# Sixteen row scatters moved from the inverse to the first kernel's stage, and the rest there chained in two lanes

## The chip, the cores and the metric

One NeuronCore of a Trainium2 chip runs the whole program in one launch. The metric is device microseconds for one execution; the profile adds one execution taken by the hardware profiler. Engines are called PE (matmul), PEld (its weight loads), DVE (vector), ACT (scalar), POOL (GpSimd) and SP (which only issues transfers); a q behind a name is that engine's instruction queue.

## The reference

Two transformer layers over 4096 tokens of width 256. Only the second is touched here: an attention approximated by landmarks beside a mixture of experts.

```python
kernel2 = softmax(Q_l @ K_l.T)                       # 64 x 64 per head and batch, 32 of them in pairs
kernel1 = softmax(Q @ K_l.T);  kernel3 = softmax(Q_l @ K.T)
SV  = (kernel1 @ iterative_inv(kernel2)) @ (kernel3 @ V)   # six iterations
out = SV @ w_proj
# experts: each token takes 4 of 16 experts
tidx, tw = route(x, router_weight, e_bias)
y = x + out + sum_over_4(tw * mlp(expert[tidx], x)) + shared_mlp(x)
```

## The kernel before, in words

The program is a row of stages, each a block of five engine programs. A block ends with a barrier: each engine's program runs to its end, drains, and signals; the next block begins on all engines together when the last has done so. The stages that matter are, in order, kernel3 (which also ranks the experts), inverse, kernel1 and experts.

The experts stage reads token rows that stand sorted by expert in an HBM buffer, `slots`. They get there by scatters: tokens are cut into 32 tiles of 128, each token goes to four slots, so there are 4 x 32 = 128 scatters, numbered choice by choice (k = 0 to 3, 32 tiles t each). One scatter is one indirect DMA that POOL issues, 128 rows of 272 floats from the tile buffer `xrows`; behind the 256 values of each row stand a tag (token and choice) and a weight (`share`), which POOL rewrites with an iota and a copy when k advances, after waiting for all landings of the k before. `EARLY` of the 128 are issued in the inverse stage, the rest in kernel1.

**inverse.** PE, ACT and DVE iterate on 64x64 matrices six times, PE then forms `W`, and an ACT copy of `W` (L1813) is the last work of theirs. DVE first computes places and shares in between. POOL waits for the places and issues its scatters (loop at L1746 to L1758), each adding 16 to the semaphore `sent` when landed; there is no wait between two scatters. At the end POOL waits for all landings (L1759).

**kernel1.** 32 steps (16 token tiles of two batches), software-pipelined. For step n PE computes scores, DVE takes the maximum and subtracts it (`shift`), ACT takes the exponential, DVE sums and inverts (`sums`), POOL multiplies (`normalise`, L1981), PE transposes, applies `W` and `w_proj`, DVE adds the residual row `k_x` (`add`, L2083). Each of these buffers is double, and the exponential of step n waits for the normalise of step n - 2. In POOL's program each iteration issues a fixed number of scatters, `per`, and then normalises the step three behind:

```python
per = -(-(TOPK * NR - early) // N)                       # L1964
def send(n, u, s):
    for i in range(early + n * per, min(early + n * per + per, TOPK * NR)):
        k, t = i // NR, i % NR
        if t == 0:
            wait(pool, sent, 16 * (i - early))           # all sent in this stage have landed
            # iota and copy: the tags and weights of choice k
        scatter(nc, slots_dram, place[:, k, t:t + 1], xrows[:, t, :]).then_inc(sent, 16)
staggered(pool, N, DEPTH, [(0, send), (3, normalise)])   # L1983
```

With `early` = 64, N = 32: `per` = 2. At the start of kernel1 SP also issues the loads of the expert weights (some 10 MB), and behind them the first `k_x`.

Of the kernel before, what the change touches and what calls it, by code (L numbers as in the profile page):

```python
# [80 lines left out]
def wait(eng, sem, value):  # L81

    if not (isinstance(value, int) and value <= 0):
        eng.wait_ge(sem, value)
# [1580 lines left out]
def scatter(nc, dst, index, src):  # L1665
    return nc.gpsimd.indirect_dma_start(out=dst, out_offset=bass.IndirectOffsetOnAxis(ap=index.bitcast(U32), axis=0), in_=src,  # L1666
                                        in_offset=None)


def inverse(nc, KTb, Vb, VTb, tbd, W, comb, rank, picked, place, share, owner, rows_dram, xrows, slots_dram, early, TOPK, NPR, ITERS,  # L1670
# [7 lines left out]
    sem = lambda name: nc.alloc_semaphore(name=name)  # L1678
# [6 lines left out]
    NR, E = comb.shape[1], comb.shape[2]  # L1685
# [13 lines left out]
    placef = sb("r_placef", [P, TOPK, NR])  # L1699
    before = sb("r_before", [1, NT, E])  # L1700
    ownerf = sb("r_ownerf", [1, NT])
    consts, counted, taken, place_ok, share_ok, tag_ok, sent = (
        sem(f"r_{n}") for n in ("consts", "counted", "taken", "place_ok", "share_ok", "tag_ok", "sent"))
    chain_p = sem("r_chain_p")
    pm = ps("i_pm", [P, 2 * NG, 4 * P])
    pq = pm[:, :, 0:4 * M].rearrange("p b (k m) -> p b k m", m=M)
# [4 lines left out]
    with nc.Block() as block:  # L1711

        @block.sync
        def _(sp):
            for i in range(2):
                half = slice(i * NR // 2, (i + 1) * NR // 2)
                sp.dma_start(xrows[:, half, 0:C], rows_dram.rearrange("(n p) c -> p n c", p=P)[:, half]).then_inc(rows_in[i], 16)

        @block.gpsimd
        def _(pool):  # L1720
            nc.gpsimd.memset(eye[:], 0.0).then_inc(id0, 1)
            for h in range(2):
                pool.wait_ge(id0, h + 1)
                nc.gpsimd.affine_select(out=eye[:], in_=eye[:], compare_op=ALU.not_equal, fill=1.0, base=-h * M,
                                        pattern=[[-1, M]], channel_multiplier=1).then_inc(id0, 1)
            pool.wait_ge(id0, 3)
            for i, v in enumerate((7.0, 15.0, 13.0)):
                nc.gpsimd.tensor_scalar(eyes[:, i, :], eye[:], v, None, ALU.mult).then_inc(eye_ok, 1)
            step = Steps(pool, chain_p)

            step(nc.gpsimd.memset(below[:], 1.0))
            step(nc.gpsimd.affine_select(out=below[:], in_=below[:], compare_op=ALU.is_gt, fill=0.0, base=0,
                                         pattern=[[1, P]], channel_multiplier=-1))
            step(nc.gpsimd.memset(ones[:], 1.0))
            step(nc.gpsimd.memset(one_e[:], 1.0))
            step(nc.gpsimd.memset(keep[:], 1.0))
            step(nc.gpsimd.memset(keep[:, :, 0:1], 0.0))
            step(nc.gpsimd.iota(fours[:], pattern=[[P, NR]], base=0, channel_multiplier=0))
            step(nc.gpsimd.iota(tiles_i[:], pattern=[[1, NT]], base=0, channel_multiplier=0))
            step(nc.gpsimd.tensor_copy(steps_[:], fours[:]))  # L1740
            nc.gpsimd.tensor_copy(tiles_f[:], tiles_i[:]).then_inc(consts, 1)

            nc.gpsimd.memset(xrows[:, :, C:], 0.0).then_inc(tag_ok, 1)
            pool.wait_ge(place_ok, 1)
            pool.wait_ge(tag_ok, 1)
            for k in range(-(-early // NR)):  # L1746

                if k:
                    pool.wait_ge(sent, 16 * k * NR)
                nc.gpsimd.iota(xrows[:].bitcast(I32)[:, :, C:C + 1], pattern=[[P * TOPK, NR], [1, 1]], base=k,  # L1750
                               channel_multiplier=TOPK).then_inc(tag_ok, 1)
                pool.wait_ge(share_ok, k + 1)
                nc.gpsimd.tensor_copy(xrows[:, :, C + 1:C + 2], share[:, k].unsqueeze(2)).then_inc(tag_ok, 1)
                pool.wait_ge(tag_ok, 2 * k + 3)
                for t in range(min(NR, early - k * NR)):
                    if k == 0 and t % (NR // 2) == 0:
                        pool.wait_ge(rows_in[t // (NR // 2)], 16)
                    scatter(nc, slots_dram, place[:, k, t:t + 1], xrows[:, t, :]).then_inc(sent, 16)  # L1758
            pool.wait_ge(sent, 16 * early)  # L1759

        @block.tensor
        def _(pe):
# [615 lines left out]
def two_layers(nc, x, Wq, bq, Wk, bk, Wv, bv, gamma, beta, Wr, br, W1, b1, W2, b2, w_qkv, w_proj, router_wT, e_bias,  # L2378
# [38 lines left out]
    with nc.cleanup_on_exit():  # L2417
        with ExitStack() as layer:
            place = layer.enter_context(nc.sbuf_tensor("place", [P, TOP_K, N // P], I32))
            share = layer.enter_context(nc.sbuf_tensor("share", [P, TOP_K, N // P], F32))  # L2420
            owner = layer.enter_context(nc.sbuf_tensor("owner", [1, NSLOT], I32))
            EARLY = 64
            with ExitStack() as lm:
                sb = lambda name, shape: lm.enter_context(nc.sbuf_tensor(name, shape, F32))
                QT = sb("QT", [P, B * C // P, T])
                KS = sb("KS", [P, B * C // P, M])
                W = sb("W", [P, NPR, 32])
                xrows = sb("x_rows", [P, N // P, XW])
                KT = xrows[:].rearrange("p n c -> p (n c)")[:, 0:B * C // P * T].rearrange("p (a t) -> p a t", t=T)
                with ExitStack() as k23:  # L2430
                    s2 = lambda name, shape: k23.enter_context(nc.sbuf_tensor(name, shape, F32))
                    comb = s2("comb", [P, N // P, E])
                    rank = s2("r_rank", [P, 2, N // P, E])
                    picked = k23.enter_context(nc.sbuf_tensor("r_picked", [P, N // P, E], BF16))
                    tbd = s2("tbd", [P, NPR, 32])
                    k2T, inv, invT = (s2(n, [P, NPR, P]) for n in ("k2T", "inv", "invT"))
                    stacked = [a[:].rearrange("p n c -> p (n c)")[:, 0:NPR * M].rearrange("p (n m) -> p n m", m=M) for a in (k2T, inv, invT)]
                    with ExitStack() as kv:
                        s3 = lambda name, shape: kv.enter_context(nc.sbuf_tensor(name, shape, F32))
                        V1 = s3("V1", [P, B, NPR // B, T // P, 32])  # L2440
                        QL, KL = (s3(n, [P, B * C // P, M]) for n in ("QL", "KL"))
                        qbd = s3("qbd", [P, NPR, P])
                        with ExitStack() as c:
                            join_and_project(nc, flat(x), xn, att, ffn, gamma, beta, x1, rows_dram, turned, w_qkv, router_wT, QT, KT, V1,
                                             QL, KL, comb, (k2T, inv, invT, qbd), B, T, C, M, c)
                        with ExitStack() as c:
                            k2 = c.enter_context(nc.sbuf_tensor("k2", [P, NPR, P], F32))
                            landmarks(nc, QL, KL, qbd, KS, k2, *stacked, T, M, DA, NPR, c)
                        with ExitStack() as c:
                            kernel3(nc, qbd, KT, V1[:].rearrange("p b q t e -> p (b q) t e"), tbd, e_bias, comb, rank, picked, GROUPS,  # L2450
                                    TOP_GROUPS, TOP_K, SCALE, T, M, NPR, c)
                    with ExitStack() as c:
                        inverse(nc, *stacked, tbd, W, comb, rank, picked, place, share, owner, rows_dram, xrows, slots, EARLY, TOP_K, NPR, ITERS, c)

                gu, d, w_in, load = expert_weights(nc, gate_w, up_w, down_w, sh_gate_w, sh_up_w, sh_down_w, C, I, E, NSH, lm)
                with ExitStack() as c:
                    kernel1(nc, QT, KS, W, w_proj, x1, load, place, share, xrows, slots, EARLY, B, T, C, M, DA, c)
                with ExitStack() as c:
                    experts(nc, turned, gu, d, w_in, owner, xrows, QT, slots, parts, flat(out), N, C, I, E, NSH, TOP_K, c)
# [37 lines left out]
```

## Time and profile before

| | us |
|---|---|
| median of 3 runs (2301.22 to 2304.65) | 2303.95 |
| the profiled execution, whole | 2305.66 |
| its span in the trace | 2303.9 |
| inverse, from first POOL instruction to the next stage's | 1689.8 to 1808.9 |
| kernel1, in the same way | 1808.9 to 1966.0 |

The profile is of one execution; the times in it are microseconds from the start of its span. An engine's busy time leaves out issuing, waiting and draining. A timeline row gives start, duration, engine, line, operation and, in brackets, how long the engine had idled before it and what ended that; a mean granted clock (PEclk) of 1.00 is 2.4 GHz and 0.50 is 1.2 GHz.

### The profile page before, as it was taken

How to read it: one execution, taken by the hardware profiler on the slowest of the kernel's cores; microseconds unless marked ns; L12 is line 12 of the kernel's file. 1: busy time of each engine (PE TensorE's matmuls, PEld its weight loads, DVE VectorE, ACT ScalarE, POOL GpSimd, SP SyncE). 2: the span in 40 equal slices, each digit the busy share in tenths (PEclk: the TensorE clock that was granted, in tenths of full speed). 3: DMA queues.
4: the chain of work that ended last, by engine and by line, in shares of the span. 5: the costliest groups of instructions: out<-in, count | busy, mean ns of one | idle time of the engine just before them, and what ended most of it. 6: DMA issues, size and time to landing. Idle time of an engine off the chain costs nothing. (4 is left out here: it accounts for less than half of the span.)

```text
span 2303.9 us, 36613 instructions
## 1 busy us (share of the span) xinstructions
PE 1922.4 (83%) x12990; PEld 1022.3 (44%) x12991; DVE 1577.0 (68%) x3804; ACT 1004.9 (44%) x1905; POOL 534.7 (23%) x580
## 2 busy tenths in 40 slices
PE   0999778999999999999999507958858588999998
PEld 0565412333333333333333105634448465788864
DVE  7985687878787878788780099637655499344446
ACT  3564301666666666666667501214523255323210
POOL 1432320000000000000000032011127688466620
PEclk9999855999999999999999858969989799999999
DMA  2476577011110202020200255200022622555555
GB/s 89 150 241 222 168 248 248 1 55 30 37 48 22 64 9 76 2 84 1 84 1 11 70 189 188 92 1 1 1 96 103 209 91 89 161 186 186 185 205 201
DMA packets 160180, 238.71 MB, mean 104 GB/s; under 512 B 17762, under 2 KB 131298, under 8 KB 158338
## 3 DMA queue, kind: packets, MB, share of 16 engines
q1 hardware_dynamic: 128418, 162.81, 22.6%
q0 software_dynamic: 18912, 60.97, 7.3%
q10 hardware_dynamic: 12672, 12.58, 1.6%
q8 instruction: 108, 1.77, 0.3%
q14 instruction: 70, 0.57, 0.1%
HBM read 116.10 MB, written 119.82 MB: 102 GB/s over the span
## 5 line engine op out<-in xcount | busy, mean ns | idle before, releaser
L960 ACT ACTIVATE c_prob<-c_pst 128x512 f32<-128x512 f32 (+1 forms) x1152 | 586.5, 577 | 431.6 <-PE c_pst L915 225.1
L989 DVE TENSOR_REDUCE c_mx<-c_pf 128x1 f32<-128x512 f32 x768 | 499.0, 685 | 44.9 <-PE c_pf L890 43.0
L890 PE MATMUL c_pf<-c_ka,c_qa 97*128 97x512 bf16 (+3 forms) x1280 | 444.6, 375 | 66.5 <-DMA c_ka<-s_kbias 25.6
L915 PE MATMUL c_pst<-c_qa,c_ka 100*128 100x512 bf16 (+3 forms) x1280 | 418.6, 352 | 15.2 <-ACT c_prob L960 5.4
L931 PE MATMUL c_po<-c_prob,c_vh 128*32 128x512 f32 (+3 forms) x2560 | 290.1, 539 | 0.0
L986 DVE CUSTOM_DVE_ANT_0 c_spare<-c_pf,c_cut 128x128 f32<-128x128 f32 (+3 forms) x512 | 241.0, 484 | 67.7 <-PE c_pf L890 67.3
L890 PEld LDWEIGHTS c_pf<-c_ka,c_qa 97*128 97x128 bf16 x1280 | 124.2, 98 | 312.8 <-DVE c_mx L989 166.2
L915 PEld LDWEIGHTS c_pst<-c_qa,c_ka 100*128 100x128 bf16 x1280 | 123.7, 98 | 283.9 <-ACT c_prob L960 206.4
L875 POOL DMA_DIRECT2D s_att<-c_att x8 | 4.3, 538 | 929.4 <-DVE c_att L1023 929.4
L1666 POOL DMA_INDIRECT s_parts<-x_yr,x_tags x144 | 140.8, 978 | 85.0 <-DVE x_yr L2334 62.2
L1666 POOL DMA_INDIRECT s_slots<-x_rows,place x128 | 128.7, 1005 | 35.4 <-issue 27.6
L2221 PE MATMUL x_ps<-x_gu,x_xs 128*128 x576 | 136.8, 380 | 0.0
L2319 DVE TENSOR_TENSOR x_h<-x_ps,x_sg 128x256 f32<-128x256 f32 x72 | 30.6, 425 | 141.6 <-ACT x_sg L2290 141.6
L2221 PEld LDWEIGHTS x_ps<-x_gu,x_xs 128*128 128x128 f32 x576 | 104.4, 191 | 11.3
L919 PE MATMUL c_pst<-c_negk,c_idb 128*128 128x128 bf16 x512 | 99.2, 223 | 0.0
L1011 DVE COPY c_osb<-c_po 128x512 f32<-128x512 f32 x32 | 21.9, 686 | 102.2 <-PE c_po L931 102.2
L931 PEld LDWEIGHTS c_po<-c_prob,c_vh 128*32 128x32 f32 x2560 | 54.9, 108 | 74.9 <-issue 49.6
L1189 PE MATMUL d_pT<-d_ident,qbd 128*128 128x128 f32 x64 | 12.8, 366 | 86.8 <-DVE qbd L1258 86.8
L1491 PE MATMUL t_p<-x_rows,t_qst 128*128 128x512 f32 x128 | 65.8, 662 | 16.9 <-POOL t_qst L1474 8.3
L2283 ACT COPY x_xs<-x_ps 128x512 f32<-128x512 f32 x72 | 42.2, 587 | 84.4 <-PE x_ps L2210 84.3
L2242 PE MATMUL x_ps<-x_d,x_hT 128*128 x288 | 74.1, 380 | 0.0
L2045 ACT ACTIVATE k_e<-k_d 128x1024 f32<-128x1024 f32 x32 | 33.9, 1058 | 85.7 <-POOL k_en L1981 51.8
(338 smaller groups left out, 3019.3 us busy)
## 6 DMA issues: line engine op xcount, KB each, us to landing
s_slots<-c_zero POOLq DMA_DIRECT2D x6, 3264.0 KB, 12.6
x_xr<-s_slots SPq DMA_DIRECT2D x72, 272.0 KB, 2.8
x_rows<-s_parts SPq DMA_DIRECT2D x8, 2048.0 KB, 8.6
c_qa<-s_qs SPq DMA_DIRECT2D x32, 384.0 KB
c_ka<-s_ks SPq DMA_DIRECT2D x32, 384.0 KB
s_vs<-b_va SPq DMA_DIRECT2D x32, 256.0 KB, 3.7
c_vh<-s_vs SPq DMA_DIRECT2D x8, 1024.0 KB, 13.7
s_qs<-b_parts SPq DMA_DIRECT2D x16, 384.0 KB, 3.2
```

Of the source, the lines that this page charges most:

```text
L890: nc.tensor.matmul(pf[:, i % NF, 0:kn], qa[0:R0, s, hh, qt * P:(qt + 1) * P], ka[0:R0, s, hh, k0:k0 + kn], start=True, stop=True).then_inc ...
L915: mm = nc.tensor.matmul(pst[:, u % NS, at:at + qn], ka[0:R1, s, hh, kt * P:(kt + 1) * P], qa[0:R1, s, hh, qb * QB + q0:qb * QB + q0 + qn], ...
L919: mm = nc.tensor.matmul(pst[:, u % NS, at:at + P], idb[:], negk[:], start=False, stop=True)
L931: mm = nc.tensor.matmul(po[HV * h:HV * h + HV, q0:q0 + qn], vh[:, s, kt, h, :], prob[:, a % NP, h, at:at + qn], start=(kt == 0), stop=(a i ...
L960: nc.scalar.activation(prob[:, g % NP, hh, 0:w], pst[:, u % NS, 0:w], ACT.Exp).then_inc(exp_ok, 1)
L986: nc.vector.tensor_tensor_reduce(spare[:, j % 2, 0:kn], pf[:, a % NF, 0:kn], cut[:, W1 - kn:], 1.0, 0.0, ALU.add, ALU.max, mx[:, fh, qt, p ...
L989: nc.vector.tensor_reduce(mx[:, fh, qt, part:part + 1], pf[:, a % NF, 0:kn], AX.X, ALU.max).then_inc(max_ok, 1)
L1491: mm = nc.tensor.matmul(p3[:, i * HT // 2:(i + 1) * HT // 2], qst[:, r % 2], KT[:, bass.ds(bm, 1), i * HT // 2:(i + 1) * HT // 2][:, 0], s ...
L1666: return nc.gpsimd.indirect_dma_start(out=dst, out_offset=bass.IndirectOffsetOnAxis(ap=index.bitcast(U32), axis=0), in_=src, in_offset=None)
L2221: mm = nc.tensor.matmul(pgu[:, m % 2, i, :], xs[:, m % 2, i, k, :], gu[:, k, bass.ds(e, 1), :].rearrange("p o n -> p (o n)"), start=(k == ...
L2242: mm = nc.tensor.matmul(pyr[:, m % 2, i, :], hT[:, m % 2, i, :], d[:, bass.ds(e, 1), :].rearrange("p o n -> p (o n)"), start=True, stop=True)
L2283: nc.scalar.copy(xs[:, n % 2], pT[:, n % 2]).then_inc(xs_ok, 1)
```

## The change

`EARLY` falls from 64 to 48. The scatters of the inverse stage get two semaphores in turn (two lanes): scatter n waits until scatter n - 2 has landed before it is issued. The text of kernel1 is as before; with `early` = 48 its `per` becomes 3 and it issues 80 scatters. Since 48 is one and a half times 32, the tags of k = 1 are written in the inverse and used for 16 scatters more in kernel1.

```diff
-    consts, counted, taken, place_ok, share_ok, tag_ok, sent = (
-        sem(f"r_{n}") for n in ("consts", "counted", "taken", "place_ok", "share_ok", "tag_ok", "sent"))
+    consts, counted, taken, place_ok, share_ok, tag_ok = (
+        sem(f"r_{n}") for n in ("consts", "counted", "taken", "place_ok", "share_ok", "tag_ok"))
+    sent = [sem(f"r_sent{i}") for i in range(2)]
...
                 if k:
-                    pool.wait_ge(sent, 16 * k * NR)
+                    for i in range(2):
+                        pool.wait_ge(sent[i], 16 * k * NR // 2)
...
-                    scatter(nc, slots_dram, place[:, k, t:t + 1], xrows[:, t, :]).then_inc(sent, 16)
-            pool.wait_ge(sent, 16 * early)
+                    n = k * NR + t
+
+                    wait(pool, sent[n % 2], 16 * (n // 2))
+                    scatter(nc, slots_dram, place[:, k, t:t + 1], xrows[:, t, :]).then_inc(sent[n % 2], 16)
+            for i in range(2):
+                pool.wait_ge(sent[i], 16 * early // 2)
...
-            EARLY = 64
+            EARLY = 48
```

## Rows read from the trace of the kernel before

**Rows 1.** The end of the inverse's block, by its line: queue instructions, duration ns, start.

```profile
L1711 ACTq DRAIN  x1: 14/14/14, 1798.5 to 1798.5; - x1
...
L1711 POOLq COMPARE_BRANCH  x1: 33/33/33, 1803.2 to 1803.2; - x1
L1711 POOLq DRAIN  x1: 5291/5291/5291, 1803.4 to 1803.4; - x1
```

**Rows 2.** Timeline, all engines, around that end.

```profile
1797.71 0.59 ACT L1813 COPY W<-i_pm 128x512 f32<-128x512 f32 x1 [2.15 <-PE i_pm L1799]
...
1800.79 0.97 POOL L1666 DMA_INDIRECT s_slots<-x_rows,place  x1 [0.30 <-issue]
...
1808.93 0.21 POOL L41 MEMSET k_ident<- 128x128 f32 x1 [7.17 <-POOLq L1711]
```

**Rows 3.** Timeline of POOL in the inverse.

```profile
1715.10 1.11 POOL L1666 DMA_INDIRECT s_slots<-x_rows,place  x1 [0.57 <-POOL x_rows L1753]
1716.52 0.98 POOL L1666 DMA_INDIRECT s_slots<-x_rows,place  x1 [0.30 <-issue]
...
1734.07 3.24 POOL L1666 DMA_INDIRECT s_slots<-x_rows,place  x1 [0.31 <-issue]
...
1757.88 0.96 POOL L1666 DMA_INDIRECT s_slots<-x_rows,place  x1 [0.31 <-issue]
1760.48 0.25 POOL L1750 IOTA x_rows<- 128x32 int32 x1 [1.64 <-DMA s_slots<-x_rows,place]
...
1761.20 1.01 POOL L1666 DMA_INDIRECT s_slots<-x_rows,place  x1 [0.28 <-POOL x_rows L1753]
```

**Rows 4.** The scatter's line: time from issue to landing (of the experts stage's scatters).

```profile
DMA to landing us min/median/max: 2.4/2.5/4.5
```

**Rows 5.** Timeline of POOL in kernel1.

```profile
1810.10 0.26 POOL L1971 IOTA x_rows<- 128x32 int32 x1
...
1811.25 1.13 POOL L1666 DMA_INDIRECT s_slots<-x_rows,place  x1 [0.28 <-POOL x_rows L1973]
...
1820.36 0.97 POOL L1666 DMA_INDIRECT s_slots<-x_rows,place  x1 [0.30 <-issue]
1821.35 1.92 POOL L1981 TENSOR_TENSOR k_en<-k_e,k_rs 128x1024 f32<-128x1024 f32 x1
1823.44 1.02 POOL L1666 DMA_INDIRECT s_slots<-x_rows,place  x1 [0.17 <-issue]
1824.76 0.97 POOL L1666 DMA_INDIRECT s_slots<-x_rows,place  x1 [0.30 <-issue]
1825.76 1.91 POOL L1981 TENSOR_TENSOR k_en<-k_e,k_rs 128x1024 f32<-128x1024 f32 x1
...
1844.55 1.90 POOL L1981 TENSOR_TENSOR k_en<-k_e,k_rs 128x1024 f32<-128x1024 f32 x1 [5.67 <-DVE k_rs L2076]
...
1928.30 1.91 POOL L1981 TENSOR_TENSOR k_en<-k_e,k_rs 128x1024 f32<-128x1024 f32 x1
```

**Rows 6.** Groups of kernel1 by line: busy us, mean ns, idle before and releasers.

```profile
L1981 POOL TENSOR_TENSOR k_en<-k_e,k_rs 128x1024 f32<-128x1024 f32 x32 | 61.1, 1912 | 7.7 <-DVE k_rs L2076 7.0
...
L2045 ACT ACTIVATE k_e<-k_d 128x1024 f32<-128x1024 f32 x32 | 33.9, 1058 | 85.7 <-POOL k_en L1981 51.8 <-DVE k_d L2068 33.9
```

**Rows 7.** One step of kernel1 as a window: busy us by engine, PEclk, DMA share.

```profile
1860.52:1864.90 4.38, 3.79 (x38) 2.60 (x36) 4.31 (x7) 2.23 (x4) 3.88 (x4) 1.00 0.26 94
```

**Rows 8.** Windows of 4 us at kernel1's head, same columns (PE, PEld, DVE, ACT, POOL).

```profile
1824.00:1828.00 4.00, 2.40 (x31) 1.52 (x29) 3.93 (x5) 1.49 (x2) 3.50 (x4) 1.00 1.02 323
...
1836.00:1840.00 4.00, 0.00 (x0) 0.00 (x0) 0.00 (x0) 0.00 (x0) 2.41 (x3) 0.86 0.91 313
1840.00:1844.00 4.00, 3.20 (x21) 1.99 (x22) 3.74 (x4) 0.92 (x1) 0.00 (x0) 0.50 0.13 36
```

**Rows 9.** The end of kernel1's block, by its line.

```profile
L1940 POOLq DRAIN  x1: 7266/7266/7266, 1957.2 to 1957.2; - x1
...
L1940 DVEq DRAIN  x1: 458/458/458, 1965.3 to 1965.3; - x1
```

## The prediction, made before the changed kernel was run

> **What bounds the kernel now.** I first followed the chain that ended last; it begins only in the experts stage, so I read the two stages of the change from their own views. First the end of the inverse's block. ACT, the last engine that computes there, ends at 1797.71 + 0.59 = 1798.30 [rows 2] and drains at 1798.5 [rows 1]. POOL issues its last scatter at 1800.79 [rows 2], leaves its program at 1803.2 when that has landed, and then drains for 5.29 us to 1808.7 [rows 1]; the next stage starts 0.23 us later, at 1808.93 [rows 2]. So POOL sets the end of this stage: the wait for the last landing and its drain cost 10 us in which nothing computes. The drain is no wait for data, which has landed; kernel1's block shows the same, POOL's drain ending at 1964.5, but there DVE's ends at 1965.76 and hides it [rows 9].
>
> Second, the timeline of POOL in kernel1. After the start a step is normalise, scatter, scatter: 1821.35, 1823.44, 1824.76, and the next normalise at 1825.76 [rows 5]; the period settles at 4.38 [rows 7]. Each normalise follows the end of a scatter without idle time: over the stage it waited for its input only 7.0 us, while the exponential waited 51.8 us for normalise [rows 6]. DVE is nearly as full, 4.31 of 4.38 us, and POOL counts only 3.88 [rows 7], but POOL's missing 0.5 us are the gaps of 0.17 and 0.30 us ahead of each scatter, in which its queue has nothing to wait for [rows 5]. POOL's order is the bound of kernel1, DVE is next by 0.07 us.
>
> **The inverse, part by part.** 16 scatters go, 16 x 1.28 us. The pitch of 1.28 is (1800.79 - 1761.20) / 31 [rows 2, 3]. The new waits chain scatter n to the landing of n - 2. A lane's period L is the time from issue to landing plus the dispatch of the next. The trace of before has no such wait; its nearest rows are the boundary of k = 1, where the iota starts 2.60 us after the last scatter's start [rows 3], the stage's last scatter, 1800.79 to 1803.2 [rows 1, 2], and the landings of the later scatters, 2.4 to 4.5, median 2.5 [rows 4]. Below, L cannot be under two pitches, 2.55 (then the waits cost nothing); above, 4.5. I take 2.8: the 2.60 and some 0.2 of dispatch, about the gap ahead of a scatter. Then scatter 1 starts at 1716.5 as before [rows 3], scatter 31 comes 15 L = 42.0 later, plus 2.3 for the long scatter (3.24 against 0.96), at 1760.8; the landing and the rewritten tags take 3.3 (1757.88 to 1761.20) [rows 3], so scatter 32 starts at 1764.1 and 33 at 1765.4; scatter 47 comes 7 L = 19.6 later at 1785.0; it lands at 1787.4, and the drain with its 0.2 ends at 1792.9. ACT's 1798.5 then ends the block, with 5.6 us to spare, and 0.23 later, at about 1798.75, kernel1 begins: 10.2 us earlier than at 1808.92. Behind POOL's waits stands only its own program, and in this block nobody waits for that but the barrier; the cover is PE, DVE and ACT's iteration. It is gone when 22 L exceeds 61.6 + 5.6, at L = 3.05; from there each 0.1 us of L costs 2.2.
>
> **Kernel1, part by part.** All times are counted from its start, 1808.93 in the old trace. Scatters per iteration go from 2 to 3, so 26 iterations issue three, one issues two and the last five none.
> (a) The head. POOL issues three iterations of scatters, and the fourth's, before the first normalise: 12 instead of 8, 4 x 1.28 = 5.1 more. The iota and copy fall away there: 1811.25 - 1810.10 = 1.15, less the scatter's own gap of 0.3 [rows 5], so 0.8 back. The first normalise moves from 12.4 to 16.7: +4.3. Its input was ready at about the old time, so nothing else is late.
> (b) The steps. Normalise 0 to normalise 23 are 23 periods with a third scatter each, 4.38 to 5.66: 23 x 1.28 = +29.4, less 1.3 because the last of them has two: +28.1.
> (c) The old trace has one stall inside: normalise 4 waited 5.67 us, to 1844.55, that is 35.6, for DVE, which itself waited for the first residual row behind the expert weights [rows 5]. In the new order normalise 4 is due at 44 anyway; the stall is hidden: -5.7.
> (d) Choice k = 2 now begins in the sixth iteration, not at the head, and its iota waits for the landing of the scatter issued just before, at 24.5 (1833.4 on the old clock). In the quiet inverse this wait was 1.64 us [rows 3]. Here the weights are being loaded: the DMA share is 0.91 to 1.02 until 1840 and 0.13 after [rows 8]. Lower end 1.64; upper end until 1840, 1840 - 1834.4 = 5.6. I take 4.5, nearer the loaded end, since the transfer queues there; with the tags and the gap it saves this is 4.5 + 0.4 = +4.9. What is late next is normalise 2, by the same 4.9. The change of k = 3 costs the same in both.
> The Trainium skill, "DMA: Bandwidth & Descriptors", section "Queues, rings and completion order", says that a DMA engine serves the queues that have work in turn, a packet from each. By that rule the scatter would not stand behind the whole load; an estimate that doubles the 1.64 gives 3.3 for the wait and a time 1.2 us below mine.
> (e) After normalise 23 no scatters are left, and DVE's 4.3 us a step rule: normalise 24 to the end of the stage. The old stage had the same tail at 4.38. The tail is taken as equal (1 us either way).
> Sum of kernel1: 4.3 + 28.1 - 5.7 + 4.9 = +31.6; normalise 23 starts 151.0 after the stage's start instead of 1928.30 - 1808.93 = 119.4 [rows 5]. The experts stage finds all slots written, as before, and is unchanged.
>
> **Sum.** -10.2 + 31.6 = +21.4 on the profiled span of 2303.9, that is 2325.3. That execution took 2305.66 as a whole, 0.07% above the median of 2303.95; added to the median the forecast is 2325.4. About 0.2%, 4.6 us, is what a measurement of this kernel can tell from no change.
>
> **Rivals.**
> *The landings are the new bound of the inverse.* If L lies at its upper end, 4.5, POOL ends 22 x 1.7 = 37.4 later, at 1830.3; kernel1 begins 21.6 later than before instead of 10.2 earlier: 2303.95 + 21.6 + 31.6 = 2357. For it speak the 4.5 and that I have no row of a waiting lane; against it that the median is 2.5 [rows 4] and that this stage's own two rows give 2.4 and 2.6 [rows 1 to 3]. Decides at L = 3.05; at 3.5 the gain of the inverse is just used up, 2336.
> *Only POOL's busy time counts.* If the gaps of 0.17 and 0.30 are slack that a fuller queue absorbs, a step with three scatters takes 3.88 + 0.97 = 4.85: (b) becomes 23 x 0.47 - 1.0 = 9.8, and the sum 4.3 + 9.8 - 5.7 + 4.9 - 10.2 = +3.1, 2307, no change. Against it: the 32 scatters of k = 1 in a row kept their gap of 0.30 to the last [rows 2, 3].
> *DVE is the bound of kernel1, and the third scatter is free.* The other side: the period stays 4.38, (b) is 0, and 4.3 - 5.7 + 4.9 - 10.2 = -6.7 gives 2297, faster. DVE's 4.31 of 4.38 speaks for it; it decides if POOL has room for 1.28 us in a step. Against it: normalise waited for DVE 7.0 us in the whole stage, the exponential for normalise 51.8 [rows 6].
> *The clock falls in kernel1.* PE is busy 3.79 of 4.38 now [rows 7] and would be so 3.79 of 5.66. At 1.2 GHz its work would double to 7.6 and bound the step: 1.9 more in each; over half of 27 steps +26, 2351. For it: after a stretch with PE idle the clock was 0.50 [rows 8]. Against: with PE busy 2.40 of 4 us it was granted 1.00 [rows 8], and its pauses here are under 2 us.
> The Trainium skill, "TensorE: Matmul & The Clock Gate", Part 1, says that the half rate is the default and that activity lifts it; by it this rival is the one to watch wherever PE is made to wait more, and the 1.00 at 2.40 of 4 us is what this trace sets against it.
>
> **How the numbers follow.** The forecast 0.81, the landings 0.08, the clock 0.05, busy time only 0.03, DVE 0.03. Its own range: (d) from 1.64 to 5.6 gives -2.9 to +1.1, the tail 1 each way: 2321 to 2328. Below, a third scatter at the smallest gap seen, 0.97 + 0.17, takes off 23 x 0.14 = 3.2 and with (d)'s lower end gives 2319; above, a lane at 3.5 or a block end that does not come earlier gives 2336. 2319 to 2336 leaves out the clock, DVE, busy time and the far landings, some 0.16. Slower is the forecast, the landings and the clock: 0.94; same 0.03; faster 0.03.
>
> **What would show it.** In the inverse: scatters 1.3 to 1.5 apart, POOL's drain over before ACT's at about 1798.5, kernel1 starting near 1798.8. In kernel1: twelve scatters ahead of the first normalise, a period of 5.66, one wait of 4 to 5 us before the iota of k = 2, no idle time ahead of normalise 4, PEclk 1.00, the stage some 31 us longer. A period under 5 would make the forecast wrong, and so would a block of the inverse that POOL still ends.

## The result, and the profile after

The kernel after takes 2337.98 us (median of 8 runs, 2336.10 to 2339.91) and the kernel before, run beside it, 2302.28 us (8 runs, 2300.35 to 2304.65): 1.0154 times as long, 95% interval 1.0143 to 1.0165, or +35.7 us. Forecast were +21.4 us and a range that ended at 2336.0. It is slower, as forecast, by 14 us more than forecast.

The profiled execution has a span of 2335.0 us. Its inverse begins some 5 us earlier on the trace's clock than in the old trace, before anything that was changed, so stages are compared from their own start below. (The two profiled spans differ by only 31.1 us: the stages of the change make up 35.0 of it, the stretch ahead of them -5.1 and what follows kernel1 +1.2.) The end of the inverse's block, by its line (queue instruction, duration in ns, start in us), against [rows 1]:

```profile
L1712 ACTq DRAIN  x1: 14/14/14, 1793.4 to 1793.4; - x1
...
L1712 POOLq COMPARE_BRANCH  x1: 33/33/33, 1801.3 to 1801.3; - x1
L1712 POOLq DRAIN  x1: 3989/3989/3989, 1801.4 to 1801.4; - x1
```

POOL still ends this block: ACT has drained at 1793.4, and POOL, with 16 scatters fewer, only at 1801.4 + 4.0 = 1805.4. The timeline of POOL in the inverse, against [rows 2, 3], says why:

```profile
1710.04 1.11 POOL L1666 DMA_INDIRECT s_slots<-x_rows,place  x1 [0.56 <-POOL x_rows L1755]
...
1733.55 0.96 POOL L1666 DMA_INDIRECT s_slots<-x_rows,place  x1 [0.45 <-DMA s_slots<-x_rows,place]
...
1763.78 0.96 POOL L1666 DMA_INDIRECT s_slots<-x_rows,place  x1 [2.11 <-DMA s_slots<-x_rows,place]
1765.05 0.96 POOL L1666 DMA_INDIRECT s_slots<-x_rows,place  x1 [0.30 <-issue]
1767.99 0.96 POOL L1666 DMA_INDIRECT s_slots<-x_rows,place  x1 [1.98 <-DMA s_slots<-x_rows,place]
1771.54 0.25 POOL L1752 IOTA x_rows<- 128x32 int32 x1 [2.59 <-DMA s_slots<-x_rows,place]
...
1772.30 1.01 POOL L1666 DMA_INDIRECT s_slots<-x_rows,place  x1 [0.32 <-POOL x_rows L1755]
...
1797.47 0.97 POOL L1666 DMA_INDIRECT s_slots<-x_rows,place  x1 [0.46 <-DMA s_slots<-x_rows,place]
1798.75 0.97 POOL L1666 DMA_INDIRECT s_slots<-x_rows,place  x1 [0.30 <-DMA s_slots<-x_rows,place]
1805.66 0.20 POOL L41 MEMSET k_ident<- 128x128 f32 x1 [5.93 <-POOLq L1712]
```

Most scatters come in pairs: the second follows the first by 1.27 us and waits for nothing, the next pair mostly waits 1.1 to 2.6 us for a landing. From the pair at 1763.78 to the next, at 1767.99, it is 4.21 us. Now and then, as at 1733.55, and again at the end, 1797.47 and 1798.75, the wait is only 0.3 to 0.5. The first 32 scatters span 58.0 us (to 1767.99, one long scatter of 3.06 us among them), so a lane's mean period, the time from one of its scatters to its next, is 58.0 / 31 x 2 = 3.74 us there; the last 16 span 26.45, a period of 3.53. From the first scatter to kernel1's first instruction the inverse takes 1805.66 - 1710.04 = 95.62 us, against 1808.93 - 1715.10 = 93.83 before: +1.8, where -10.2 was forecast.

The timeline of POOL in kernel1, first its head, then its end, against [rows 5]:

```profile
1807.03 1.44 POOL L1666 DMA_INDIRECT s_slots<-x_rows,place  x1 [0.15 <-issue]
1808.78 1.48 POOL L1666 DMA_INDIRECT s_slots<-x_rows,place  x1 [0.31 <-issue]
...
1822.05 0.97 POOL L1666 DMA_INDIRECT s_slots<-x_rows,place  x1 [0.30 <-issue]
1823.04 1.92 POOL L1987 TENSOR_TENSOR k_en<-k_e,k_rs 128x1024 f32<-128x1024 f32 x1
1825.13 1.01 POOL L1666 DMA_INDIRECT s_slots<-x_rows,place  x1 [0.17 <-issue]
...
1828.70 1.92 POOL L1987 TENSOR_TENSOR k_en<-k_e,k_rs 128x1024 f32<-128x1024 f32 x1
1830.79 1.02 POOL L1666 DMA_INDIRECT s_slots<-x_rows,place  x1 [0.16 <-issue]
1836.86 0.25 POOL L1977 IOTA x_rows<- 128x32 int32 x1 [5.05 <-DMA s_slots<-x_rows,place]
...
1957.81 3.76 POOL L1987 TENSOR_TENSOR k_en<-k_e,k_rs 128x1024 f32<-128x1024 f32 x2
1964.54 1.90 POOL L1987 TENSOR_TENSOR k_en<-k_e,k_rs 128x1024 f32<-128x1024 f32 x1 [2.97 <-DVE k_rs L2082]
1968.62 1.90 POOL L1987 TENSOR_TENSOR k_en<-k_e,k_rs 128x1024 f32<-128x1024 f32 x1 [2.18 <-DVE k_rs L2082]
...
1995.89 0.20 POOL L41 MEMSET x_ident<- 128x128 f32 x1 [7.18 <-POOLq L1946]
```

Twelve scatters stand ahead of the first normalise; a step is normalise and three scatters with only the gaps of 0.17 and 0.30 us between them, 1823.04 to 1828.70, 5.66 us; the iota of k = 2 waits 5.05 us for a landing; once the scatters are out (the pair at 1957.81), normalise waits for DVE, and a step takes 4.08 us (1964.54 to 1968.62). kernel1 takes 1995.89 - 1805.66 = 190.23 us against 157.04: +33.2, where +31.6 was forecast. With the inverse's +1.8 that is +35.0, and the medians' +35.7 leave 0.7 unexplained, less than the runs of one kernel differ by.

Three more views of kernel1: the groups by line (against [rows 6]), two steps as windows (against [rows 7]; us, busy us of PE, PEld, DVE, ACT and POOL, PEclk, DMA share, GB/s), and the end of its block (against [rows 9]).

```profile
L1987 POOL TENSOR_TENSOR k_en<-k_e,k_rs 128x1024 f32<-128x1024 f32 x32 | 61.0, 1910 | 14.4 <-DVE k_rs L2082 13.9
...
L2051 ACT ACTIVATE k_e<-k_d 128x1024 f32<-128x1024 f32 x32 | 33.9, 1058 | 114.8 <-POOL k_en L1987 86.0 <-DVE k_d L2074 28.8
```

```profile
1849.00:1854.65 5.65, 4.05 (x40) 2.84 (x40) 5.49 (x7) 2.37 (x4) 4.86 (x5) 1.00 0.35 119
...
1940.00:1945.65 5.65, 5.42 (x42) 3.59 (x42) 3.33 (x5) 2.53 (x4) 4.85 (x5) 0.81 0.31 100
```

```profile
L1946 POOLq DRAIN  x1: 8592/8592/8592, 1986.7 to 1986.7; - x1
...
L1946 DVEq DRAIN  x1: 458/458/458, 1994.2 to 1994.2; - x1
```

The exponential waits 86.0 us for normalise, 34 more than before: POOL's order is the bound of all steps that scatter. The 13.9 us for which normalise waits for DVE are the tail without scatters. (DVE's 5.49 us in the first window are seven operations; a step has five.) In the window at 1940 the clock is 0.81 and PE busy 5.42 of 5.65 us, and the step is no longer than at 1.00. POOL's drain now ends the block, at 1995.3, 0.6 after DVE's.

### The profile page after: what moved, and what is told of

The parts are those of the page before. It is cut to its first block and busy times, and to the rows that moved or that the text cites. A ratio compares the mean times of both kernels' runs of the same rounds, so it can differ in the third digit from the quotient of the medians.

```text
span 2335.0 us, 36617 instructions
## 1 busy us (share of the span) xinstructions
PE 1929.8 (83%) x12990; PEld 1028.2 (44%) x12991; DVE 1579.3 (68%) x3804; ACT 1005.6 (43%) x1905; POOL 533.6 (23%) x580
## 5 line engine op out<-in xcount | busy, mean ns | idle before, releaser
L2289 ACT COPY x_xs<-x_ps 128x512 f32<-128x512 f32 x72 | 42.3, 587 | 85.4 <-PE x_ps L2216 85.3
L2015 PE MATMUL k_pt<-k_ident,k_en 128*128 128x128 f32 x256 | 40.8, 310 | 40.6 <-POOL k_en L1987 40.6
```

The source lines that it names most:

```text
L2289: nc.scalar.copy(xs[:, n % 2], pT[:, n % 2]).then_inc(xs_ok, 1)
```

## Why the lanes are slow: the transfers beside them

Where do landings take long? The view of the DMA queues, over the part of the changed kernel's inverse in which the other engines still work (1772 to 1793.4) and then over the rest of the stage (1793.4 to 1801). Columns of a queue's row: packets, MB, share of 16 engines; of an issue's row: count, median us to landing.

```profile
q8 instruction: 6, 0.10, 1.8%
...
s_slots<-x_rows,place POOLq DMA_INDIRECT x12, 3.5
```

```profile
s_slots<-x_rows,place POOLq DMA_INDIRECT x5, 2.4
```

In the first stretch a queue named "instruction" moves a packet of 16 KB about every 3.6 us, and scatters land in 3.5 us; in the second that queue has no row, and they land in 2.4. These packets are program text, by the queue's name; that they are PE's is what e4 and e8 below show. So the theory that the experiments had to try: **a landing takes 2.4 us, and 3 to 4.5 when such a load of program falls into it.** Rivals were that two lanes or two semaphores in turn are slow in themselves, and that busy engines slow the transfers.

## The experiments

The expectations give the theories of the time by letters; what follows is said in words. e1 to e3 were timed together on one chip and e6 on another, each beside the kernel before.

**e1_move_only.** On the kernel before, the move without the lanes:

```diff
-            EARLY = 64
+            EARLY = 48
```

> The kernel before with EARLY = 48 and no lanes. If the moved scatters cost what the prediction worked out and the lanes are what was mis-sized, POOL is done in the inverse well ahead of ACT, the next stage begins some 0.25 us after ACT's drain (10 us earlier than before) and kernel1 is 33 us longer, as with the full change: about 2325 us, ratio 1.010. If instead the lanes cost nothing and the move alone makes the change slow, it comes out like the full change, 2338.

Measured: 2327.79 us (4 runs) against 2303.40 (7 runs), ratio 1.0103 [1.0086, 1.0120], +24.4. The end of its inverse, by its line:

```profile
L1711 POOLq DRAIN  x1: 3984/3984/3984, 1781.0 to 1781.0; - x1
...
L1711 ACTq DRAIN  x1: 14/14/14, 1797.3 to 1797.3; - x1
```

POOL has drained at 1785.0, ACT ends the block 12 us later, and kernel1 begins 85.5 us after the first scatter: -8.3 against before. kernel1 takes 189.45, +32.4. This is the course that the prediction described, without the lanes. The gain is 8.3 us and not 10.2 because ACT drains 85.3 us after the first scatter here and 83.4 in the kernel before; over the traces of this case with six iterations that time varies from 83.4 to 86.8, and why is not shown.

**e2_lanes_only.** The changed kernel with all 64 scatters in the inverse:

```diff
-            EARLY = 48
+            EARLY = 64
```

> The full change with EARLY back at 64: 64 scatters in two lanes in the inverse, kernel1 as before. Theory A (landings are slow only while PE's program is loaded by DMA, 16 KB at a time through the same engines): mean pitch 1.8 us until ACT ends, 83 us after the first scatter, then about 1.35; the inverse ends 22 us later than before, kernel1 is unchanged: about 2325 us. Theory B (two chained scatters land slowly whatever PE does): the pitch stays near 1.77 to the last scatter, the inverse ends 30 us later: about 2333 us. If the lanes cost nothing: 2302 us.

Measured: 2331.79 us against 2303.40, ratio 1.0118 [1.0101, 1.0135], +28.4. kernel1 begins 121.5 us after the first scatter, +27.7, and takes 156.12, 0.9 less than before. POOL's timeline around the end of the other engines' work (ACT drains at 1799.0):

```profile
1797.31 0.97 POOL L1666 DMA_INDIRECT s_slots<-x_rows,place  x1 [2.02 <-DMA s_slots<-x_rows,place]
...
1800.01 0.97 POOL L1666 DMA_INDIRECT s_slots<-x_rows,place  x1 [0.46 <-DMA s_slots<-x_rows,place]
...
1802.71 0.97 POOL L1666 DMA_INDIRECT s_slots<-x_rows,place  x1 [0.45 <-DMA s_slots<-x_rows,place]
```

The lanes alone cost as much as the whole move. By its time the run is nearer to the expectation that two chained scatters are slow by themselves (2333) than to the one that the loads make them so (2325); the timeline decides for the second. The wait of 2.02 us ahead of a pair falls to 0.46 as the other engines stop, and the lane's period to 1802.71 - 1800.01 = 2.70 us. Two lanes are not slow in themselves; up to there they were slower than expected, with 2.0 us from scatter to scatter in place of 1.8.

**e3_lanes3.** The changed kernel with three lanes:

```diff
-    sent = [sem(f"r_sent{i}") for i in range(2)]
+    sent = [sem(f"r_sent{i}") for i in range(3)]
...
-                    wait(pool, sent[n % 2], 16 * (n // 2))
+                    wait(pool, sent[n % 3], 16 * (n // 3))
...
```

> The full change with three lanes instead of two (scatter n waits for n - 3). If the lane period is a landing of 3.5 us and 0.25 of dispatch, three lanes need 1.25 us a scatter, under the issue pitch of 1.28: the scatters come 1.28 to 1.4 apart, the inverse ends with ACT and the time is that of the move alone, about 2325 us. Theory C (each wait itself costs POOL some 0.5 us): the mean pitch stays near 1.8 and the time near 2338.

Measured: 2328.07 us against 2303.40, ratio 1.0109 [1.0092, 1.0125]: the time of e1, which has no lanes. kernel1 begins 85.9 us after the first scatter. The DMA queues from 1711 to 1760:

```profile
q8 instruction: 9, 0.15, 1.4%
...
s_slots<-x_rows,place POOLq DMA_INDIRECT x34, 2.5
```

The loads of program are there too. But with three lanes a scatter is due again only after three of POOL's own pitches, 3 x 1.28 = 3.84 us, and most landings are over by then: in its timeline only 8 of the 48 scatters are released by a landing. With two lanes a scatter is due after 2.55 us, and a landing that a load has lengthened is not over then.

**e4_iters2.** The changed kernel with two iterations of the inverse in place of six, so that the other engines finish early (the other four are left out, so `W` is another):

```diff
-    M, ITERS = 64, 6
+    M, ITERS = 64, 2
```

> The full change with two iterations of the inverse instead of six (four iterations of matmuls, polynomials and copies are left out, so W is another). PE, ACT and DVE are done some 35 us after the first scatter instead of 83. Theory A: from there the landings are 2.4 us and the pitch falls to about 1.35, so that the last scatter starts 77 us after the first, not 89, and the time is about 2326. Theory B: pitch and end as in the full change, 89 us and 2338.

Measured: 2319.22 us in a single run, whose inverse is shorter. In its trace PE, DVE and ACT stop at about 1745. The windows and DMA queues of the 40 us from there (columns as above):

```profile
1745.00:1785.00 40.00, 0.00 (x0) 0.00 (x0) 0.00 (x0) 0.06 (x1) 26.97 (x30) 0.54 0.27 99
```

```profile
q0 software_dynamic: 1369, 3.94, 26.6%
...
s_slots<-x_rows,place POOLq DMA_INDIRECT x28, 2.4
```

No load of program, and 28 scatters in two lanes at a pitch of 1.35 us. The last scatter starts 72.6 us after the first, earlier than either expectation had it (77 and 89). With quiet engines the lanes cost nearly nothing; whether that is for the loads or for the engines, this run does not say.

**e8_iters2_small_matmuls.** As e4, and 1000 tiny matmuls in PE's program behind the last ones of `W`; DVE and ACT stay idle:

```diff
+            for _ in range(1000):
+                nc.tensor.matmul(pm[0:1, 1, 0:1], VTb[two[0], 0, 0:1], VTb[two[0], 0, 0:1], start=True, stop=True,
+                                 tile_position=(0, 0))
```

> Two iterations of the inverse (four are left out, so W is another) and behind them 1000 added matmuls of one column on one weight column: PE's program is again loaded at a high rate, while ACT and DVE stand still and PE computes next to nothing. Theory A: while they run, landings are again up to 3.5 to 4 us and the mean pitch 1.6 to 1.8, and after them 2.4 and 1.35. Theory D: landings stay at 2.4 and the pitch at 1.35 from the end of the second iteration on, as with two iterations alone.

Measured: 2332.82 us in a single run. A window of it, and the DMA queues from 1745 to 1793:

```profile
1745.00:1770.00 25.00, 22.96 (x892) 22.47 (x889) 0.00 (x0) 0.00 (x0) 11.91 (x14) 0.54 0.22 76
```

```profile
q8 instruction: 12, 0.20, 1.7%
```

The loads are back, one in 4 us, and the lanes are as slow as in the full change: a mean pitch of 1.80 us over the last 16 scatters of the stage (1770.37 to 1797.44), a lane period of 3.6. Matmuls of one column by one row suffice for it, and DVE and ACT have no part in it.

**e7_k1_two_sems.** The changed kernel with two semaphores in turn, and no new waits, for the scatters of kernel1:

```diff
-                    scatter(nc, slots_dram, place[:, k, t:t + 1], xrows[:, t, :]).then_inc(sent, 16)
+                    scatter(nc, slots_dram, place[:, k, t:t + 1], xrows[:, t, :]).then_inc(sent[(i - early) % 2], 16)
...
```

> The full change with two semaphores in turn in kernel1 too, without waits between the scatters, so that their landings can be read there; the time stays at 2338. In kernel1's steady part all compute engines are busy, but the programs are loaded seldom (7 loads of 16 KB in 106 us in the kernel before). Theory A: the median landing there is 2.4 to 2.5 us. Theory D (the work of PE, ACT and DVE slows the scatters): 2.8 to 3.5, as in the inverse.

Measured: 2338.73 us in a single run, that of the change. kernel1's steady part, 1845 to 1955, as a window, by its DMA queues, and by the scatters' landings:

```profile
1845.00:1955.00 110.00, 84.17 (x702) 57.27 (x700) 80.57 (x96) 44.21 (x60) 94.11 (x81) 0.91 0.28 97
```

```profile
q8 instruction: 5, 0.08, 0.3%
...
s_slots<-x_rows,place POOLq DMA_INDIRECT x60, 2.5
...
DMA to landing us min/median/max: 2.4/2.5/4.5
```

Here all engines work, PE 84 of 110 us, and 60 scatters on two semaphores in turn land in 2.5 us in the median. What differs from the inverse is the loads, 5 in 110 us and one of a second such queue. Read one by one, 52 of the 60 landings take 2.4 or 2.5 us and eight take 2.8 to 4.5, and these eight stand, alone or two in a row, at the six loads. So neither busy engines nor the two semaphores make a landing long, and within one stage it is the loads that pick the long ones out.

**e5_lane1.** The changed kernel with one lane, so that each landing stands alone:

```diff
-    sent = [sem(f"r_sent{i}") for i in range(2)]
+    sent = [sem(f"r_sent{i}") for i in range(1)]
...
-                    wait(pool, sent[n % 2], 16 * (n // 2))
-                    scatter(nc, slots_dram, place[:, k, t:t + 1], xrows[:, t, :]).then_inc(sent[n % 2], 16)
+                    wait(pool, sent[n % 1], 16 * (n // 1))
+                    scatter(nc, slots_dram, place[:, k, t:t + 1], xrows[:, t, :]).then_inc(sent[n % 1], 16)
...
```

> The full change with one lane: each scatter waits for the one before it, so only one is in flight and its landing is measured alone. Theory A (DMA loads of PE's program stand in the way): still 2.4 us to land where no such load falls, up to 3.5 to 4 where one does; pitch 2.7 to 3.6 while PE runs, 2.7 after it; 47 pitches of about 3.0 put the last scatter 141 to 150 us after the first and the time near 2395. Theory E (the two chained scatters slow each other): one alone always lands in 2.4, pitch 2.7 throughout, last scatter at 132 us.

Measured: 2391.62 us in a single run, against 2303.35 for the kernel before. With one scatter in flight each gap between two issues can be looked up by itself. The DMA view of two gaps, 1721.34 to 1725.26 and 1725.26 to 1727.96; the GB/s are those of 40 equal slices of the gap:

```profile
GB/s 0 0 0 0 0 0 0 0 0 0 0 0 0 0 0 478 311 355 311 45 0 0 0 0 0 44 0 0 0 44 0 0 0 0 0 0 0 0 0 0
...
q8 instruction: 1, 0.02, 1.6%
...
s_slots<-x_rows,place POOLq DMA_INDIRECT x1, 3.7
```

```profile
GB/s 0 0 0 0 0 0 0 0 0 0 0 0 0 0 0 0 0 0 0 0 0 0 64 580 322 516 322 193 65 0 0 0 0 0 0 0 0 0 0 0
...
s_slots<-x_rows,place POOLq DMA_INDIRECT x1, 2.4
```

Without a load the scatter moves in one burst, over at 29 of 40 slices of 2.70 us, 2.0 us after issue, and it lands at 2.4. With one, the burst is over at the same time, but two more small amounts move at about 2.5 and 2.9 us (slices 26 and 30 of 3.92), and it lands at 3.7. Each of these is 44 GB/s for 0.098 us, 4.3 KB or four rows of 272 floats; two are eight rows, a sixteenth of the scatter. Of the 24 gaps from 1712.64 to 1795.41, six hold no load, and all six are 2.69 or 2.70 us. Eighteen hold one (the longest, 4.76, two): three of these are 2.70 to 2.72, and fifteen 3.28 to 4.76. No gap is long without a load. Where the load falls tells the two kinds apart: in the three short gaps it moves 0.1, 2.0 or 2.4 us after the issue, and nothing comes late; in the fifteen long ones it moves 0.7 to 1.5 us after it, one or two small amounts come behind the burst, and the next scatter is issued 0.95 to 1.07 us behind the last of them (once 1.49). After PE's end 23 scatters land in 2.4 us, as in e4.

**e6_first_rows.** On the kernel before, the stall of kernel1 that [rows 5] show, taken away: the first two residual rows are loaded ahead of the expert weights.

```diff
-            load_ahead(sp)
...
-            staggered(sp, N, DEPTH, [(6, load)])
+            for n in range(2):
+                load(n, n // 2, n % 2)
+            load_ahead(sp)
+            for n in range(2, N):
+                load(n, n // 2, n % 2)
```

> The kernel before, with the first two loads of the residual rows issued ahead of the expert weights in kernel1. The stall of 5.67 us ahead of the fifth normalise, which in the full change was hidden by the longer steps, should go: about 2298 us, ratio 0.9975 to 0.998. If the third row's load, still behind the weights, holds DVE instead, 2 to 3 us of that come back.

Measured: 2299.85 us (11 runs) against 2303.35 (15 runs), ratio 0.9982 [0.9973, 0.9991], faster than both kernels. Its normalise, in the groups by line of kernel1:

```profile
L1983 POOL TENSOR_TENSOR k_en<-k_e,k_rs 128x1024 f32<-128x1024 f32 x32 | 61.0, 1910 | 2.1 <-DVE k_rs L2078 1.4
```

It waits 1.4 us for DVE in place of 7.0 [rows 6], and kernel1 takes 151.22 us in place of 157.04, -5.8. That is the 5.67 that the prediction's step (c) priced. The medians give -3.5, with an interval of -6.2 to -2.1 that holds the -5.8.

## Why the prediction was wrong, by its steps

**The step that failed** is "I take 2.8", the lane's period in the inverse. Counted as the prediction counts it (from scatter 1 and from scatter 33, the excess of the long scatter apart), L measures 3.63 us over the first 32 scatters and 3.59 over the last 16, beyond the point of 3.05 from which, by the prediction's own working, the landings decide. Its terms show the miss: scatter 31 comes 12.3 us later than forecast (58.0 in place of 45.7 after the first), the landing ahead of k = 1 takes 1.0 more, the last 16 scatters 5.5 more, and the shorter drain gives back 1.3. That is 17.5 us on POOL's end; the 5.6 to spare are used up first, and 11.9 remain, all but 0.1 of the gap between -10.2 and +1.8. The rival *the landings are the new bound of the inverse*, with 0.08, is what happened; at L = 3.5 it gave 2336.

The reason is in how 2.8 was read. Undisturbed it was right: 2.70 in e2 and e5. But both rows it came from were taken in quiet moments: the last scatter lands after PE's end [rows 1, 2], and the landing ahead of k = 1 [rows 3] met no load. The DMA queues of the kernel before around that boundary, 1744 to 1764, and then for it alone, 1757.88 to 1760.48:

```profile
q8 instruction: 5, 0.08, 1.7%
```

```profile
q0 software_dynamic: 99, 0.29, 30.2%
```

Five loads in 20 us; in those 2.6 the scatters' own queue (q0) stands alone. That was chance: in e1, whose inverse has the same code up to there, the iota of k = 1 starts 4.12 us after the scatter ahead of it, and one load falls between.

```profile
1754.38 0.96 POOL L1666 DMA_INDIRECT s_slots<-x_rows,place  x1 [0.30 <-issue]
1758.50 0.25 POOL L1750 IOTA x_rows<- 128x32 int32 x1 [3.16 <-DMA s_slots<-x_rows,place]
```

Before the change no scatter waited for another's landing, so the loads cost nothing and nothing in the waits pointed to them. The 4.5 in [rows 4] was the sign, of another stage, that was read and set aside for the median; a chain pays the mean of its links, and the median of the landings here was 3.5.

The Trainium skill, "DMA: Bandwidth & Descriptors", section "Anatomy of one DMA — SWDGE (gpsimd) path", puts the fixed cost of such a transfer at about 2.0 us, most of it the confirmation of the last write. With 2.4 us the undisturbed landing is near it. The share differs in this trace: in e5 the burst is over 2.0 us after the issue, and the landing is only 0.4 us behind it. Beside the loads the landing took 3.5 us, so the fixed cost is no constant here.

**Kernel1's steps held**, with +33.2 for +31.6. Measured against (a): normalise 0 at 17.4 us in place of 16.7, as the first two scatters took 1.44 and 1.48 us. (b): a period of 5.66, as forecast. (c): no idle time ahead of normalise 4, and e6 gives its price by itself. (d): a wait of 5.05 in place of 4.5, within its bounds. By (a) and (d) normalise 23 starts at 152.15, not 151.0. (e): the tail is 0.4 longer, as POOL's drain outlasts DVE's. For (d), the estimate of 3.3 drawn from the Trainium skill's rule that a DMA engine serves its queues in turn ("DMA: Bandwidth & Descriptors", section "Queues, rings and completion order") was too low here.

**The drain was sized wrong** as a fixed 5.29: with 48 scatters it is 3.99. This helped by 1.3 in the inverse, and hurt by 0.6 at kernel1's end.

**The other rivals.** Busy time alone: refuted, the gaps of 0.17 and 0.30 stay in every step. DVE as the bound with a free third scatter: refuted by the period. The clock: it did fall, to 0.81 in the window at 1940, so the sign "PEclk 1.00" was missed, and PE nearly filled the step there, 5.42 of 5.65 us, but it did not bind: the step is as long as at 1.00.

**What stays open.** How a load holds a scatter up is seen only from outside. A load, a single packet, keeps one of the 16 DMA engines busy for about 1.0 us (1.6% of 16 x 3.92), while the delays are 0.6 to 2.1 us, so one load ahead in a queue is not all of it. The two late amounts in e5 are as large as one engine's share of a scatter, which speaks for that share coming late behind the load. That it does, and why by up to 2.1 us, is argued, not shown.

## What to carry to other kernels

A wait for a landing costs what a landing takes beside everything else that moves at that time: look at the DMA queues of the stretch, instruction loads too, before you take a duration from a quiet moment. Chain on landings only with as many lanes as cover the long ones: three lanes on 48 scatters cost nothing that the runs could tell (e3 beside e1), two on 64 cost 28 us. And operations moved to a stage that their engine bounds can cost more than their own pitch. The 16 scatters cost 33.2 us in kernel1, 2.1 us each and not 1.28: `per` is rounded up from 2.5 to 3, which puts 26 more of them ahead of normalise 23, and the steps behind it, which have none left, still take the 4.08 us that DVE needs. Spread evenly, 16 x 1.28 = 20.5 us would be the estimate; no run tried it.

## What the runs showed of the hardware

Loading PE's program, 16 KB about every 4 us while an unrolled program runs, lengthens the landing of a small scatter from 2.4 us to between 3 and 4.5 when a load falls shortly ahead of its data (e5); the loads came back with 1000 added matmuls of one column (e8), so it takes no large matmuls to bring them.

POOL's drain at the end of a block is no constant. It grows with the scatters that the block has issued: 3.98 to 3.99 us after 48 (after, e1, e3), 5.29 and 5.30 after 64 (before, e2), each begun when all had landed; that is 83 ns a scatter. In kernel1, whose drain includes other waiting, POOL ends 5.3 us after its last normalise with 64 scatters in the block, and 6.6 with 80, the same 83 ns.
